# Graph edge convolution: picking x rows 64 columns wide into one PSUM bank, 29 picked steps in place of 28

### What is the reference?

```python
mean = jnp.mean(x, axis=0)
var = jnp.mean(jnp.square(x - mean), axis=0)
xn = (x - mean) * jax.lax.rsqrt(var + BN_EPS) * gamma + beta
xi, xj = xn[dst], xn[src]                       # 200000 x 64 each
feat = jnp.concatenate([xi, xj - xi], axis=-1)
h = jax.nn.relu(feat @ W1 + b1)                 # 128 wide
msg = h @ W2 + b2                               # 64 wide
agg = jax.ops.segment_max(msg, dst, num_segments=N_NODES)
agg = jnp.where(jnp.isfinite(agg), agg, 0.0)
x = _layernorm(x + jax.nn.relu(agg), axis=-1)
```

### What does the change do?

The three parts of x are all picked 64 columns wide, half 0 into partitions 0 to 63 and half 1 into partitions 64 to 127 of one bank, ps_g; before, two parts stood side by side in a 128-column matmul per half, and the third was added 64 columns wide, into two banks. ScalarE's copy of a picked step shrinks from 128x1024 to 128x512, and the hidden layer of a picked step contracts 64 rows per half and not 128. The second bank, ps_t, takes the turned maxima, which before shared ps_mr with the messages. PICKED is 29. The sums of k-2 come behind picking, and at the end the turn of NI-2 comes ahead of the last hidden layer.

```diff
-    PICKED = 28
+    PICKED = 29
...
-        ps_g = pb("ps_g", [P, 2, GE])
+        ps_g = pb("ps_g", [P, GE])
+        ps_t = pb("ps_t", [P, GE])
...
                 def take_picked(k):
                     act.wait_ge(segment_ps, picked.index(k) + 1)
-                    act.activation(xp, ps_g[:, :, :], ACT.Copy).then_inc(x_sb, 1)
+                    act.activation(xg[:, k % 2, :], ps_g[:, :], ACT.Copy).then_inc(x_sb, 1)
 
                 def take_rows(j):
                     act.wait_ge(turn_ps, j + 1)
-                    act.activation(rows[:, j % 2, :, 0:C], ps_mr[:, :].rearrange("p (t c) -> p t c", c=C),
+                    act.activation(rows[:, j % 2, :, 0:C], ps_t[:, :].rearrange("p (t c) -> p t c", c=C),
                                    ACT.Copy).then_inc(rows_sb, 1)
...
-                def wide(n):
-                    t = n % TN
-                    for h in range(2):
-                        last = pe.matmul(ps_g[:, h, :], xtab[0:PN, t, 0:2, :].rearrange("p w c -> p (w c)"),
-                                         oh[0:PN, n % NOH, h * GE:(h + 1) * GE], start=t == 0, stop=t == TN - 1)
-                    if t == TN - 1:
-                        last.then_inc(segment_ps, 1)
-
-                def narrow(n):
-                    for h in range(2):
-                        pe.matmul(ps_g[h * C:(h + 1) * C, h, :], xtab[0:PN, n % TN, 2, :],
-                                  oh[0:PN, n % NOH, h * GE:(h + 1) * GE], start=False, stop=False)
-
                 def select(n, upto):
-                    if n < upto and n % TN == 0:
-                        parts = (wide, narrow)
-                    else:
-                        parts = (narrow, wide)
                     for m in range(n, upto):
+                        t = m % TN
                         if m < TN and (m % TG == 0 or m == n):
                             pe.wait_ge(x_lo, m // TG + 1)
                         pe.wait_ge(oh_ready, m + 1)
-                        parts[0](m)
-                    for m in range(n, upto):
-                        parts[1](m)
+                        for w in range(NPC):
+                            for h in range(2):
+                                last = pe.matmul(ps_g[h * C:(h + 1) * C, :], xtab[0:PN, t, w, :], oh[0:PN, m % NOH, h * GE:(h + 1) * GE],
+                                                 start=(t == 0 and w == 0), stop=(t == TN - 1 and w == NPC - 1))
+                        if t == TN - 1:
+                            last.then_inc(segment_ps, 1)
...
                 def turn(j):
                     pe.wait_ge(run_ready, j + 1)
                     for t in range(TG):
-                        last = pe.transpose(ps_mr[:, t * P:(t + 1) * P], runmax[:, j % 2, t * P:(t + 1) * P], ident[:, :])
+                        last = pe.transpose(ps_t[:, t * P:(t + 1) * P], runmax[:, j % 2, t * P:(t + 1) * P], ident[:, :])
                     last.then_inc(turn_ps, 1)
...
                     for h in range(2):
-                        if k in picked:
-                            last = pe.matmul(ps_h[:, h, :], w_xs[:, :], xp[:, h, :], start=False, stop=True)
-                        else:
-                            last = pe.matmul(ps_h[:, h, :], w_xs[h * C:(h + 1) * C, :], xg[h * C:(h + 1) * C, k % 2, :],
-                                             start=False, stop=True)
+                        last = pe.matmul(ps_h[:, h, :], w_xs[h * C:(h + 1) * C, :], xg[h * C:(h + 1) * C, k % 2, :],
+                                         start=False, stop=True)
                     last.then_inc(hid_ps, 1)
...
                     if 1 <= k < LAST:
-                        older(k)
+                        messages(k - 1)
                     if k + 1 in picked:
                         pe.wait_ge(x_sb, taken.index(k + 1) + 1)
                     select(n, n + fill[k])
                     n += fill[k]
+                    if 2 <= k < LAST:
+                        pe.wait_ge(rows_sb, k - 1)
+                        sums_of(k - 2)
...
                 sums_of(NI - 3)
+                turn(NI - 2)
                 hidden_layer(NI - 1)
-                turn(NI - 2)
```

More of the change, by code:

```diff
@@ L206, in edge_conv_program @@
         pick = best[:, 5 * GE:5 * GE + 2 * TG * 2 * SL].rearrange("p (u n s) -> p u n s", u=2, s=SL)
-        xp = best[:, 7 * GE:9 * GE].rearrange("p (h e) -> p h e", h=2)
         a_st = oh[:, :, :].rearrange("p n e -> p (n e)")[:, 0:2 * AS * TG * NPC * HID]\
@@ L244, in edge_conv_program @@
         ps_xt = [ps_x, ps_k]
-        ps_a = [ps_x, ps_mr, ps_k, ps_g[:, 1, :]]
+        ps_a = [ps_x, ps_mr, ps_k, ps_t]
         ps_order = ps_acc[0:1, 0:1]
         node_keys_ps = ps_k[0:PN, :].bitcast(bf16)
-        ps_sum = ps_g[:, 0, 0:1]
-        ps_var = ps_g[:, 0, 1:2]
-        ps_bias = ps_g[:, 0, 2:3]
+        ps_sum = ps_g[:, 0:1]
+        ps_var = ps_g[:, 1:2]
+        ps_bias = ps_g[:, 2:3]
         ps_slot = ps_mr[0:SR, 0:1]
@@ L744, in _ @@
                 norm_std(*ends[NI - 2])
+                take_rows(NI - 2)
                 hidden(NI - 1)
-                take_rows(NI - 2)
                 norm_square(*ends[NI])
```

### What did one profiled run look like?

How to read it: one execution, slowest core, us unless ns; L and a number is a source line. 1 busy time by engine, 2 the same in 40 slices (tenths; PEclk the granted TensorE clock), 3 DMA queues, 4 the chain that set the end, 5 groups by cost and what they waited for, 6 DMA issues and landing times. The chain is left out here.

```text
span 1708.5 us, 31787 instructions
## 1 busy us (share of the span) xinstructions
PE 1599.6 (94%) x12117; PEld 874.4 (51%) x12305; DVE 1292.7 (76%) x2070; ACT 872.1 (51%) x968; POOL 1286.3 (75%) x1356
## 2 busy tenths in 40 slices
PE   4579999999999999999999999999999999999994
PEld 3334555555555555555555555555555555555542
DVE  5558787787877877878878778778787787787863
ACT  4555554555455554555555455555555545555553
POOL 7777777777777777777777777777777777777776
PEclk7579999999999999999999999999999999999998
DMA  6744344443444445434444444434433444444431
GB/s 176 222 134 119 99 122 117 119 125 100 125 111 127 110 111 131 123 102 120 116 127 107 111 130 123 114 109 117 127 106 100 139 114 120 114 117 117 105 99 33
DMA packets 132833, 202.32 MB, mean 118 GB/s; under 512 B 74828, under 2 KB 76937, under 8 KB 132648
## 3 DMA queue, kind: packets, MB, share of 16 engines
q0 software_dynamic: 43440, 85.03, 22.9%
q1 hardware_dynamic: 87946, 115.04, 21.0%
q10 hardware_dynamic: 1294, 0.20, 0.1%
HBM read 189.19 MB, written 12.60 MB: 118 GB/s over the span
## 5 line engine op out<-in xcount | busy, mean ns | idle before, releaser
L532 POOL DMA_INDIRECT xb<-b_dram,src_ix x1248 | 1182.1, 947 | 380.4 <-issue 336.8
L944 DVE TENSOR_SCALAR oh<-ps_k 128x1024 bf16<-128x1024 bf16 x1372 | 849.3, 678 | 1.0
L1174 PE MATMUL ps_g<-oh,xtab 128*128 128x512 bf16 x2556 | 587.2, 380 | 27.5 <-issue 26.2
L1174 PEld LDWEIGHTS ps_g<-oh,xtab 128*128 128x128 bf16 x2744 | 253.2, 98 | 347.8 <-issue 66.5
L706 ACT ACTIVATE best<-ps_mr 128x512 f32<-128x512 f32 x196 | 116.9, 596 | 533.4 <-PE ps_mr L1224 520.5
L1181 PE MATMUL ps_g<-oh,xtab 128*64 128x512 bf16 x2744 | 329.5, 379 | 0.8 <-DVE oh L944 0.8
L997 DVE TENSOR_TENSOR best<-ps_acc,last_key 128x336 f32<-128x336 f32 x196 | 99.0, 505 | 267.2 <-PE ps_mr L1224 261.2
L711 ACT ACTIVATE hid<-ps_h,bias 128x1024 f32<-128x1024 f32 x196 | 218.2, 1113 | 156.0 <-PE ps_h L1243 102.1
L1018 DVE TENSOR_TENSOR_SCAN runmax<-rb,runmax,ps_mr 128x512 f32<-128x512 bf16 x196 | 249.8, 1275 | 58.6 <-PE ps_mr L1218 57.0
L667 ACT ACTIVATE best<-best,ones 126x1024 bf16<-126x1024 bf16 x196 | 225.2, 1149 | 6.4
L1218 PE MATMUL ps_mr<-hid,w 128*64 128x512 f32 x784 | 213.2, 622 | 14.4 <-ACT best L706 14.4
(11 more groups left out here) (181 smaller groups left out, 538.8 us busy)
## 6 DMA issues: line engine op xcount, KB each, us to landing
kb<-keys_dram SPq DMA_DIRECT2D x98, 504.0 KB
rb<-reset_dram SPq DMA_DIRECT2D x98, 256.0 KB
xb<-b_dram,src_ix POOLq DMA_INDIRECT x1248
src_t<-in_src SPq DMA_DIRECT2D x56, 256.0 KB
aw<-a_dram SPq DMA_DIRECT2D x196, 31.5 KB
a_dram<-oh SPq DMA_DIRECT2D x6, 672.0 KB, 3.9
xwin<-xp_dram SPq DMA_DIRECT2D x196, 10.5 KB
out<-y SPq DMA_DIRECT2D x182, 10.5 KB
```

The costliest lines, as they stand in the source:

```text
L532: pool.indirect_dma_start(xb[:, u, t, h, :], None, b_dram[:, :], bass.IndirectOffsetOnAxis(ap=src_ix[:, b, q + t, h:h + 1], axis=0))\
L944: dve.tensor_scalar(oh[0:PN, n % NOH, :], node_keys_ps, n % TN + 0.5, None, ALU.is_equal).then_inc(oh_ready, 1)
L1174: last = pe.matmul(ps_g[:, h, :], xtab[0:PN, t, 0:2, :].rearrange("p w c -> p (w c)"), oh[0:PN, n % NOH, h * GE:(h + 1) * GE], start=t == ...
```

### What were the times without the change?

| | |
|---|---|
| time, median of 3 runs | 1713.1 us (1710.63 to 1715.35) |
| profiled execution, its own time | 1710.31 us |
| its span | 1708.5 us |
| TensorE matmul busy | 1599.6 us (94%) |
| VectorE busy | 1292.7 us (76%) |
| GpSimd busy | 1286.3 us (75%) |
| ScalarE busy | 872.1 us (51%) |
| mean granted TensorE clock | 0.972 |

### Faster or slower?

About level: a run takes 0.17% more time than it did.

| | before | after |
|---|---|---|
| time, median of 40 runs | 1712.33 us (1709.57 to 1715.91) | 1715.5 us (1713.88 to 1717.15) |
| profiled execution, its own time | 1710.31 us | 1715.49 us |
| its span | 1708.5 us | 1713.6 us |
| TensorE matmul busy | 1599.6 us | 1639.4 us |
| TensorE picking matmuls | 2744 of 128 columns, 2744 of 64 | 8526 of 64 |

The ratio of after to before is 1.0017, 95% interval 1.0012 to 1.0022: the change made the kernel 0.17% slower, some 3 us. I had forecast 1702.5 us.

A forecast was written before the change was run, and what follows sets the result against it. GpSimd's gathers were taken to set the end, with TensorE some 5 us behind: 1713.1 - 10.0 (8 gathers) - 1.1 (earlier turn) = 1702. Forecast 1702.5 us, range 1699 to 1711, faster with 0.77.

The forecast's parts named there:

- the 40 and more that I had counted on: TensorE's forecast savings: 21 us from the hidden product, up to 19 us from the width switch, and unsized shorter message waits.
- 8 gathers, 10.0 us off the chain that sets the end: GpSimd's row gathers: one gathered step removed takes 8 x 1.25 = 10.0 us off the chain setting the end.
- 49 tiles, 32 us: TensorE's picking: the 29th picked step adds 49 tiles at 0.65 us each, 32 us.
- The doubt about one bank: In the slower case (0.11): the two 64-column halves into one bank don't run fully side by side on TensorE.
- The picked step's hidden product, 21 us: TensorE's hidden product of a picked step goes from 1.88 to 1.13 us, 28 x 0.75 = 21 us saved.
- The switch between the two widths goes, up to 19 us: TensorE's switch between wide and narrow picking, about 0.1 us in nearly 190 steps, disappears, saving up to 19 us.
- the way to the other side: Slower, chance 0.11: switch moves to the sums, halves not fully side by side; TensorE grows 15 us, time about 1722.
- Its other condition: Second part of the slower case (0.11): the two halves into one bank don't run fully side by side.
- the 5 us of slack: TensorE follows the gathers by some 5 us, read from its 5.20 us idle before the last gather lands.
- My sum for TensorE: TensorE's balance of the 29th step's 32 us against savings of 21 and up to 19: ends about 10 us shorter.
- Messages no longer wait for the turned maxima to leave their bank: TensorE's messages stop waiting for the turned maxima to leave their bank; a saving without a size of its own.
- The earlier turn ahead of the last hidden layer: At the end, turning the next-to-last maxima before the last hidden layer hides 1.06 us in the last gather's wait.

### Why was the prediction wrong?

**The main cause.** The 29th picked step took 8 gathers, 10 us of work, off GpSimd and put 31.7 us on TensorE, which had only 4 to 5 us to spare; the rest of the change gave back 22 us, not the 40 and more that I had counted on. TensorE ended about 10 us later and took over the end. The numbers that show it: with 28 picked steps in the new form the kernel took 1711.07 us against 1715.5 us with 29, and TensorE's matmuls waited 21.4 us for gathers; with 29 they waited for none, and the chain that ended last was 93% TensorE.

**"8 gathers, 10.0 us off the chain that sets the end": right in kind, and worthless.** The last gather started 8.1 us earlier, 1677.9 in place of 1686.0. It just was no longer the last thing.

**"49 tiles, 32 us": right.** A tile costs 0.6475 us in both forms, from the distance between steps of seven and of nine tiles (7.891 and 9.186 us after; 7.845 and 9.14 us before). Two 64-column matmuls into the two halves of one bank start every 0.216 us as a pair, as one 128-column matmul does. The doubt about one bank was unfounded.

**"The picked step's hidden product, 21 us": nearly right.** With 64 rows in place of 128 it starts the next work after 1.06 us in place of 1.81 us; a picked step with nine tiles went from 10.045 to 9.37 us, 0.675 us, 18.9 us over 28.

**"The switch between the two widths goes, up to 19 us": this step failed.** It didn't go, it moved. Before, it stood between the narrow and the wide picking, 0.11 us of the 4.64 us of seven tiles. After, it stands between the sums and the turn, 0.10 us, and the turn behind it takes 0.05 us more. With the sums put back ahead of picking it stood between picking and turn, 4.63 us in place of 4.53 us. A step has column halves in one stretch and full width in the other in all three orders, and leaving the halves is paid once. The 160 gathered steps up to the last picking thus cost 7.2 us more (0.045 us each). Only the steps in which the old form began a new set of 49 tiles had a switch more: there it picked wide first and narrow second, so it left the sums' column halves, went back into halves and left them again. Timeline of before:

```profile
224.11 0.63 PE L1262 MATMUL ps_acc<-best 128*42 128x65 f32 x16
224.67 4.06 PE L1174 MATMUL ps_g<-oh,xtab 128*128 128x512 bf16 x17
228.66 2.13 PE L1181 MATMUL ps_g<-oh,xtab 128*64 128x512 bf16 x18
230.72 0.66 PE L1224 MATMUL ps_mr<-ident,runmax 128*128 128x128 f32 x4
231.21 0.60 PE L1243 MATMUL ps_h<-best,aw 126*128 126x512 bf16 x2
231.65 1.88 PE L1250 MATMUL ps_h<-best,w_xs 128*128 128x512 f32 x4
```

Sums to wide is 0.56 us in place of 0.46 us, the 18 wide matmuls take 3.99 us in place of 3.89 us, the nine pairs 2.06 us in place of 1.95 us, and the turn 0.49 us in place of 0.44 us; the 0.11 us from narrow to wide fall away. Such a step was 0.22 us longer than others with as many tiles; there were 26 behind the first twelve steps, 5.7 us in all, and these did go. Together the switches cost about 1.5 us more, where I had counted 19 us less. I had named the switch's move as the way to the other side and given it too little weight. Its other condition, that the halves fail to run side by side, wasn't needed: by my own terms, 32 - 21 = 11 us with the switch merely kept is already more than the 5 us of slack. The Trainium skill, TensorEngine Tiling (Array Packing), section Key Properties, says that changing the tiling mode drains TensorE; the tenth of a microsecond agrees with that, wherever it was put.

**Waits: not sized, and larger than the switch.** My sum for TensorE was 32 - 21 - 19 = 8 us shorter, and messages that wait less were to make it about 10, without a size of their own. At the turn behind the last picking 27 of the picked steps' hidden products have passed, 0.67 us less each. The steps' lengths add up to 31.7 - 18.1 + 7.2 + 0.2 (a picked step is that much longer than a gathered one) + 1.1 (three steps with a single tile, as long as with none) = +22.1 us, and TensorE was 9.9 us later: 12.2 us came back otherwise. So the nearness of 11 us, by my own terms, to 9.9 us is luck, large terms of both signs that cancel. Read from the traces by the lengths of the steps, the 12.2 us are these:

- 5.7 us: the 26 steps with a switch more.
- 2.8 us: six waits of the messages for ScalarE's copy of the turned maxima, 0.21 to 0.86 us each, that the changed kernel doesn't have.
- 1.4 us: the last step with tiles. There the old form went over all its tiles with narrow pairs first, one every 0.216 us, while the last one-hots came from VectorE every 0.60 us.
- 1.9 us: a shorter start of the loop.
- Some 0.4 us, spread.

Only the share of the sums' place behind picking is shown by an experiment. With the sums put back ahead of picking the kernel took 1720.14 us, and the turn behind the last picking came 4.5 us later: 2.3 us at the start of the loop, where TensorE then stood idle 7.56 us and the change picks seven tiles, and 2.2 us in three later steps, where the sums then waited some 0.5 us each for VectorE. With the sums ahead the changed kernel would thus have gained nothing at the start, and would have had waits that before had not. In the old form with 29 picked steps the waits grew by some 3 us, which is the larger part of why that kernel came out at 1744.53 us, above the 1738 to 1742 us expected.

**"Messages no longer wait for the turned maxima to leave their bank": worth nothing alone** (1720.73 us without the second bank, 1720.14 us with it, the sums ahead of picking in both). The six waits of the messages in the old form had gone with the new picking form even where the bank was shared; in that trace two others stood, 0.82 and 0.12 us, in steps where the sums had waited before. Why ScalarE's copy came late in the six is open.

**From 9.9 us to 5 us at the end.** The seven stores of the last nodes run one behind the other on GpSimd, 1.87 us each, and the first needs a result that comes some 28 us after the last picking. From the turn behind the last picking to the end takes 47.3 us in the changed kernel (1666.27 to 1713.6). Put at before's 1656.40 us this gives 1703.7 us, 4.8 us below its span of 1708.5 us: that was TensorE's true slack, near the 5.20 us read from its wait. 9.87 - 4.8 = 5.1 us, as the two spans differ; over 40 runs each, the medians differ by 3.2 us. The earlier turn ahead of the last hidden layer, forecast at 1.1 us, gained nothing that can be seen in the times: with TensorE late there was no wait to hide it in, and with 28 picked steps, where there was one, the time equalled before's (1711.07 and 1711.4 us). The 1.06 us that I had read for it is also a turn at the lower clock (granted clock 0.52 from 1690 to 1693 us); at 1.00 the same four transposes start the next work after 0.44 us.

### What carries over to other kernels?

When work moves from one full engine to another full one, write down both budgets per step, and take starts, not durations, over one whole step. Here 0.05 us a step, over 160 steps, came to 7 us of cost where 19 us of gain had been hoped for. A cost of switching between two ways of using an engine goes away only if one of the two ways goes away; merging the stretches around it moves it. And where a change frees one engine, first ask with how much slack the other follows: 4 to 5 us can't carry 32 us unless each term that is to pay for it has been read from a step that already has it.

### What did the runs show of the hardware?

- Two 64-column bf16 matmuls into the two partition halves of one bank run fully side by side: 42 of them start over 4.53 us, 0.216 us a pair, the same as one matmul of 128 columns.
- Leaving the column halves for full width costs 0.10 to 0.11 us in each of three places where it stood, and the four fp32 transposes of a turn start the next work after 0.49 us where they follow 64- or 42-column matmuls, 0.44 us where they follow wide ones.
- Going into the halves costs about as much: the hidden layer's two bf16 matmuls start 128-column work after 0.44 us (231.21 to 231.65 us in before) and 64-column messages after 0.52 us (804.75 to 805.27 us after).
- TensorE's granted clock fell around its waits for the last gathers. Before, it was 1.00 from 1680 to 1685 us, 0.52 from 1690 to 1693 us, behind the idle 5.20 us, and 1.00 again from 1693 us. In the new form with 28 picked steps the waits were longer, and the stretch of the last turn ran at 0.61, in before at 1.00 (0.50 is the lower level, 1.2 GHz, and 1.00 the upper, 2.4 GHz). The columns are stretch; length; busy us and instructions of PE, PEld, DVE, ACT, POOL; granted clock; DMA share; GB/s. First the new form with 28 picked steps, then before:

```profile
1696.00:1699.00 3.00, 1.81 (x19) 1.42 (x20) 1.45 (x5) 0.89 (x2) 2.39 (x3) 0.61 0.13 7
```

```profile
1696.00:1699.00 3.00, 1.31 (x20) 0.95 (x20) 1.69 (x8) 0.89 (x2) 1.88 (x2) 1.00 0.13 7
```

The last turn took 1.03 us there and 0.66 us in before, so some 0.4 us of what the earlier turn could have saved was given back, by these two traces.
